# Query transposes of the first layer's late row tiles moved from TensorE to a DMA, with the half-precision split done in SBUF behind the norm

## The chip, the cores and the metric

One core of a Trainium2 chip runs the whole program. The metric is device time in microseconds (us), the median of several executions. The engines are TensorE (PE in the profile; its weight loads are PEld), VectorE (DVE), ScalarE (ACT), GpSimd (POOL) and SyncE (SP), which here does nothing but issue DMAs. Each engine runs its own instructions in order; between engines they wait on semaphores.

## What is computed

Two attention layers and two mixture-of-experts layers on x of 2 x 1024 x 256, each added to x. The first attention layer, cut to what matters here (the second has no norm of the queries, scales them by 1/8 and takes its bias from an input):

```python
xn = ln(x, g_norm)
q = (xn @ Wq).reshape(b, n, 16, 64).transpose(0, 2, 1, 3)
k, v = split(xn @ Wkv)            # one key and value head, shared by the 16 query heads
q = l2norm(q) * q_scale           # norm over the 64 numbers of a head
k = l2norm(k) * k_scale
sim = einsum('bhid,bjd->bhij', q, k) * 8 + rel_pos_bias   # and a null key, causal, masked
out = einsum('bhij,bjd->bhid', softmax(sim), v)
x = x + ln(out @ Wout, g_out)
```

## The kernel before

**Tiling.** Each attention layer goes over 8 row tiles of 128 rows. Row tile t sees t + 1 blocks of 128 keys (causal), so a late tile costs more than an early one. Within a row tile there are 8 units of 4 heads of one batch element: 64 units a layer, 128 in all, numbered u. A unit takes 4 slots, one head each; slot n = 4m + k, with k from 0 to 3. All engines run through the same loop over n, each with its part of a software pipeline. In slot n

- PE computes the scores of head n + 3 (L1741, L1742), transposes the probabilities of head n in one or two groups (L1881) and multiplies those of head n - 1 with the values (L1525 to L1527);
- DVE adds bias to the scores of head n + 2 and takes the maximum (L1327), then makes the low half `p_lo` of each transposed group of head n (L1431);
- ACT takes the exponential of head n + 1 (L899), then makes the high half `p_hi` of each group (L1006);
- POOL does small work of the norm, the null key and the outputs.

Products of near-fp32 precision are made of fp16 halves: a number is its fp16 rounding (high half) plus what is left (low half).

**The queries before.** For unit u, PE projects four heads (128 rows x 256) into the PSUM bank `aux` at k = 1 of m = u - 3. In the first layer ACT squares them into `q_sq` (L929) and copies them to `q_n` in SBUF (L932); DVE sums the squares (L1457); at k = 2 POOL makes the reciprocal norms (L678, L679) and multiplies `q_n` by them (L682, which counts up `q_nd`). At k = 3 of m = u - 2, PE transposes `q_n` in two fp32 128 x 128 turns into `aux` (L1768); ACT writes the high halves to `q_b` in two instructions (L920); DVE subtracts and writes the low halves to `q_a` in two (L1365); POOL copies the high halves from `q_b` to `q_a` (L625). `q_a` then holds high halves over low halves, and `q_b` high halves over a constant. Scores of u begin in slot 4u - 3, which waits for POOL's copy (`q_dup`).

**In the second layer** (u >= 64, where `queries_by_dma` is true) the halves are made with rows still on partitions: ACT's high half (L938) and DVE's low half (L1358) read the projection in PSUM and write them side by side to `q_16`, which is the memory of `q_n` read as fp16. SP then issues one transposing DMA per unit from `q_16` to `q_a` (L431), after DVE's low half and after the last scores of unit u - 2; POOL copies the high halves from `q_a` to `q_b` (L622), after the DMA has landed. In the last four row tiles of this layer the attention outputs are transposed by a DMA as well (L421); in the first layer PE turns them (L1848).

**The bank `aux`.** Projections, query turns, output turns and output products (`y`, L1525 to L1527 on `wo`) of the late tiles share it. `take` lets PE write there only when what was there before has been read: the `y` product at k = 0 waits for DVE's L1365 of k = 3. ACT moves `y` out (L913), and POOL adds it up (L745).

**SP's queue.** In the loop over pairs of units g it issues, in this order: the query DMAs of units 2g - 2 and 2g - 1, output DMAs, the bias of pair g (L456, for which it waits until DVE has read the bias of pair g - 2), and now and then a load of the next weights (L412).

Of the kernel before, what the change touches and what calls it, by code (L numbers as in the profile page):

```python
# [21 lines left out]
F16 = mybir.dt.float16  # L22
# [71 lines left out]
def model(nc, a, out):  # L94
# [3 lines left out]
    with ctx:  # L98
# [26 lines left out]
        q_n = sb("q_n", [P, 2, UW])  # L125
        q_16 = q_n[:, :, :].bitcast(F16).rearrange("p a (h e d) -> p a h e d", h=HU, e=2)
        q_sq = sb("q_sq", [P, HU, DH])
# [41 lines left out]
        w_nkf = sb("w_nkf", [P, KC, H])  # L169
        null_p = moe_w[:, 1536:1536 + INNER]  # L170
        null_t = sb("null_t", [P, 2, B, H])
        null_v = sb("null_v", [P, DH])
# [77 lines left out]
        def queries_by_dma(u):  # L250

            return u >= U0

# [170 lines left out]
        def turn_queries(eng, u):  # L424

            if not (u < NU and queries_by_dma(u)):
                return
            eng.wait_ge(s["q_low"], query_turns(u))
            if u >= 2:
                eng.wait_ge(s["scores"], HU * (u - 1))  # L430
            eng.dma_start_transpose(q_a[:, u % 2, :].rearrange("p (h q) -> p h q", q=P),  # L431
                                    q_16[:, u % 2, :, :, :].rearrange("p h e d -> p (h e d)")).then_inc(s_queries[u % 2], 16)

# [64 lines left out]
        def _(sp):  # L498
# [27 lines left out]
            for g in range(2, STEPS * HG):  # L526
                if g % HG == 0 and g <= 3 * HG:
                    write_table(sp, g // HG)
                turn_queries(sp, 2 * g - 2)
                turn_outputs(sp, 2 * g - 5)  # L530
                turn_queries(sp, 2 * g - 1)
                turn_outputs(sp, 2 * g - 4)
                load_bias(sp, g)
                if n_jobs < 10 and g == load_at(n_jobs) + 1:
                    load_job(sp, n_jobs)
                    n_jobs += 1
# [253 lines left out]
        def _(act):  # L790
# [80 lines left out]
            for n in range(FIRST, LAST):  # L871
# [42 lines left out]
                if k == 3 and 0 <= m + 2 < NU and not queries_by_dma(m + 2):  # L914
# [4 lines left out]
                    for e in range(2):  # L919
                        ac.activation(heads(q_b[0:DH, u % 2, :], e),  # L920
                                      first[e * DH:(e + 1) * DH, 0:UW].rearrange("p (c q) -> p c q", q=P), ACT.Copy)\
                            .then_inc(s["q_hi"], 1)
                if k == 1 and 0 <= m + 3 < NU:
                    u = m + 3
                    act.wait_ge(s["q_proj"], u + 1)
                    if u < U0:
                        if u >= 1:
                            act.wait_ge(s["q_ss"], u)
                        ac.activation(q_sq[:, :, :].rearrange("p h d -> p (h d)"), first[:, 0:UW], ACT.Square)\  # L929
                            .then_inc(s["q_sq"], 1)  # L930
                    if u < U0:
                        ac.activation(q_n[:, u % 2, :], first[:, 0:UW], ACT.Copy).then_inc(s["q_na"], 1)  # L932
                    else:
                        if query_turns(u - 2) > 0:
                            act.wait_ge(s_queries[u % 2], 16 * pair_turns(u - 2))
                        else:
                            act.wait_ge(s["q_t"], u - 1)
                        ac.activation(q_16[:, u % 2, :, 0, :], first[:, 0:UW].rearrange("p (h d) -> p h d", h=HU),  # L938
                                      ACT.Copy, scale=DH ** -0.5 / WS).then_inc(s["q_high"], 1)
# [97 lines left out]
        def _(dve):  # L1037
# [240 lines left out]
            for n in range(FIRST, LAST):  # L1278
# [76 lines left out]
                if k == 1 and U0 <= m + 3 < NU:  # L1355
                    u = m + 3
                    dve.wait_ge(s["q_high"], query_turns(u))
                    ve.scalar_tensor_tensor(q_16[:, u % 2, :, 1, :], first[:, 0:UW].rearrange("p (h d) -> p h d", h=HU),  # L1358
                                            DH ** -0.5 / WS, q_16[:, u % 2, :, 0, :], ALU.mult, ALU.subtract)\
                        .then_inc(s["q_low"], 1)  # L1360
                if k == 3 and 0 <= m + 2 < NU and not queries_by_dma(m + 2):
                    u = m + 2
# [563 lines left out]
```

## Time and profile before

| | |
|---|---|
| Time, median of 3 | 1589.85 us (1588.85 to 1589.87) |
| The profiled execution | 1590.79 us, of which the span is 1589.0 us |
| PE busy | 1416.8 us, 89% of the span |
| DVE busy | 1357.6 us, 85% |
| ACT busy | 1117.0 us, 70% |
| POOL busy | 902.1 us, 57% |
| DMA queue q1 | 105.52 MB, 23.4% of the engines' span |

Busy shares are averages over parts of different make: the first layer ends near 690 us, the second near 1240 us, and the rest are the expert layers. A busy PE is not PE at its peak, since matmuls overlap in its pipeline: the step from one start to the next tells what one costs. The rows below show late row tiles of the first layer, and two of the second for comparison.

### The profile page before, as it was taken

The numbers are of one execution on the slowest core, as the hardware profiler recorded it, in microseconds if no ns is written. First come the engines' busy times: TensorE is split into PE (matmuls) and PEld (weight loads), VectorE is DVE, ScalarE is ACT, GpSimd is POOL, SyncE is SP. The second block draws the span as 40 slices with busy tenths as digits, with TensorE's granted clock in tenths as the row PEclk, the third lists the DMA queues.
The fourth block names the chain that finished last, engine by engine and source line by source line (L and its number), as shares of the span: only waits on it lengthen the run. The fifth ranks groups of instructions, "written<-read, shape, count | busy, mean of one in ns | idle before, by whom it ended". The sixth has DMA issues, their size and how long they took to land. (4 is left out here: it accounts for less than half of the span.)

```text
span 1589.0 us, 45236 instructions
## 1 busy us (share of the span) xinstructions
PE 1416.8 (89%) x15572; PEld 1063.1 (67%) x15572; DVE 1357.6 (85%) x3565; ACT 1117.0 (70%) x2933; POOL 902.1 (57%) x1766
## 2 busy tenths in 40 slices
PE   4777878888999999977789999999999899999998
PEld 2556656666777777765667777777778566666665
DVE  6667888999999999976788998989899888888887
ACT  4566778887989998866778888888888533333332
POOL 6766778775656556577776454535343466622222
PEclk9899999999999999999999999999999999999999
DMA  5001211122211232223333234444443100000000
GB/s 161 18 29 55 83 52 55 61 68 74 81 63 73 95 107 82 65 55 58 94 98 98 78 95 106 130 97 112 124 129 103 38 27 21 1 1 1 14 14 27
DMA packets 102177, 109.08 MB, mean 69 GB/s; under 512 B 55146, under 2 KB 78784, under 8 KB 101952
## 3 DMA queue, kind: packets, MB, share of 16 engines
q1 hardware_dynamic: 100644, 105.52, 23.4%
q8 instruction: 128, 2.10, 0.6%
q10 hardware_dynamic: 1308, 0.67, 0.3%
q14 instruction: 97, 0.79, 0.2%
HBM read 91.41 MB, written 2.17 MB: 59 GB/s over the span
## 5 line engine op out<-in xcount | busy, mean ns | idle before, releaser
L1431 DVE TENSOR_TENSOR p_lo<-tp,p_hi 128x256 f16<-128x256 f32 (+3 forms) x896 | 422.2, 495 | 94.6 <-ACT p_hi L1006 88.4
L1881 PE MATMUL tp<-ident,probs 128*128 128x128 f32 x2304 | 416.8, 281 | 14.4 <-DVE p_lo L1431 12.2
L1006 ACT ACTIVATE p_hi<-tp 128x256 f16<-128x256 f32 (+3 forms) x896 | 389.8, 445 | 46.6 <-PE tp L1881 28.5
L899 ACT ACTIVATE probs<-biased,neg_max 128x256 f32<-128x256 f32 (+7 forms) x512 | 395.5, 773 | 14.4 <-DVE neg_max L1327 12.1
L1741 PE MATMUL sc<-k_a,q_a 128*128 128x512 f16 (+3 forms) x768 | 254.1, 331 | 76.3 <-DVE neg_max L1327 59.3
L1525 PE MATMUL op<-v_s,p_hi 128*128 128x64 f16 x2304 | 297.2, 194 | 18.4 <-DVE o_raw L1303 9.2
L1881 PEld LDWEIGHTS tp<-ident,probs 128*128 128x128 f32 x2304 | 263.0, 141 | 57.1 <-DVE p_lo L1431 42.7
L1527 PE MATMUL op<-v_s,p_lo 128*128 128x64 f16 x2304 | 296.8, 193 | 0.0
L1526 PE MATMUL op<-v_s,p_hi 128*128 128x64 f16 x2304 | 296.8, 193 | 0.0
L1525 PEld LDWEIGHTS op<-v_s,p_hi 128*128 128x128 f16 x2304 | 219.8, 99 | 36.7 <-DVE o_raw L1303 21.0
L1742 PE MATMUL sc<-k_b,q_b 128*128 128x512 f16 (+3 forms) x768 | 241.4, 328 | 0.0
L1526 PEld LDWEIGHTS op<-v_s,p_hi 128*128 128x128 f16 x2304 | 211.2, 98 | 9.5
L1527 PEld LDWEIGHTS op<-v_s,p_lo 128*128 128x128 f16 x2304 | 211.5, 98 | 0.0
L1327 DVE CUSTOM_DVE_ANT_0 biased<-sc,bias,neg_null 128x128 f32<-128x128 f32 (+7 forms) x256 | 205.8, 804 | 4.9 <-PE sc L1742 3.6
L1327 DVE CUSTOM_DVE_ANT_0 biased<-sc,bias,null_t 128x128 f32<-128x128 f32 (+7 forms) x256 | 205.8, 804 | 1.0
L615 POOL TENSOR_TENSOR p_lo<-probs,p_hi 128x512 f16<-128x512 f32 x80 | 92.5, 1156 | 176.6 <-ACT p_hi L869 176.6
L1741 PEld LDWEIGHTS sc<-k_a,q_a 128*128 128x128 f16 x768 | 74.9, 98 | 140.8 <-DVE neg_max L1327 86.4
L664 POOL TENSOR_TENSOR o_n<-o_raw,r_den 128x256 f32<-128x256 f32 x128 | 78.5, 613 | 140.4 <-DVE o_raw L1303 139.8
L869 ACT ACTIVATE p_hi<-probs 128x512 f16<-128x512 f32 x80 | 50.4, 630 | 130.5 <-DVE probs L1209 130.5
L863 ACT ACTIVATE biased<-sc 128x512 f32<-128x512 f32 x80 | 47.7, 596 | 91.1 <-PE sc L1527 91.1
L1197 DVE SCALAR_TENSOR_TENSOR x<-tp,comb,x 128x256 f32<-128x256 f32 x256 | 105.6, 474 | 0.0
L899 ACT ACTIVATION_READ_ACCUMULATOR probs<-biased,neg_max 128x1 f32 x512 | 99.8, 195 | 0.0
(359 smaller groups left out, 3479.3 us busy)
## 6 DMA issues: line engine op xcount, KB each, us to landing
bias<-rel_table SPq DMA_DIRECT2D x4, 2048.0 KB, 9.5
bias<-in_fside_16xSxS SPq DMA_DIRECT2D x4, 2048.0 KB, 9.0
bias<-rel_table SPq DMA_DIRECT2D x4, 1792.0 KB, 7.3
bias<-in_fside_16xSxS SPq DMA_DIRECT2D x4, 1792.0 KB, 8.8
bias<-rel_table SPq DMA_DIRECT2D x4, 1536.0 KB, 6.1
bias<-in_fside_16xSxS SPq DMA_DIRECT2D x4, 1536.0 KB, 7.6
bias<-rel_table SPq DMA_DIRECT2D x4, 1280.0 KB, 5.8
bias<-in_fside_16xSxS SPq DMA_DIRECT2D x4, 1280.0 KB, 6.8
```

Source lines behind the costliest of these rows:

```text
L615: gp.tensor_tensor(h_lo[:, en % 4, :], h_f[:, en % 2, :], h_hi[:, en % 4, :], ALU.subtract)\
L899: ac.activation(probs[:, i % 2, 0:w], biased[:, i % 2, 0:w], ACT.Exp, bias=neg_max[:, u % 2, i % HU:i % HU + 1], scale=-1.0, accum_out=row ...
L1006: ac.activation(p_hi[:, gi % 4, 0:nb * P], tp[gi % 2][:, 0:nb * P], ACT.Copy)\
L1197: ve.scalar_tensor_tensor(x_t, tp[i // 2][:, (i % 2) * D:(i % 2 + 1) * D], weight, x_t, ALU.mult, ALU.add).then_inc(f["y"], 1)
L1327: ve.tensor_tensor_reduce(out=biased[:, i % 2, 0:w], in0=sc[i % 2][:, 0:w], in1=bias[:, g % 2, i % HU, 0:w], scale=-1.0, scalar=null_of(u) ...
L1431: ve.tensor_tensor(p_lo[:, gi % 4, 0:nb * P], tp[gi % 2][:, 0:nb * P], p_hi[:, gi % 4, 0:nb * P], ALU.subtract).then_inc(s["p_lo"], 1)
L1525: te.matmul(out_, l_hi, r_hi, start=first, stop=False)
L1526: te.matmul(out_, l_hi, r_lo, start=False, stop=False)
L1527: return te.matmul(out_, l_lo, r_hi, start=False, stop=last)
L1741: te.matmul(o_, q_a[:, u % 2, cols], k_a[layer][:, bt, c0:c0 + cw], start=True, stop=False)
L1742: last = te.matmul(o_, q_b[:, u % 2, cols], k_b[layer][:, bt, c0:c0 + cw], start=False, stop=True)
L1881: last = te.transpose(tp[gi % 2][:, jj * P:(jj + 1) * P], probs[:, n % 2, (j0 + jj) * P:(j0 + jj + 1) * P], ident[:, :])
```

## The change

`queries_by_dma` becomes true from unit 32 on, so for 32 units more: those of row tiles 4 to 7 of the first layer (five to eight blocks of keys). For these units the query turns on PE (L1768), L920 on ACT, L1365 on DVE and the copy L625 on POOL go away. In their place, at k = 0 of m = u - 2, ACT makes the high half from the normed `q_n` in SBUF (after POOL's L682), DVE the low half from `q_n` and that high half, SP issues the transposing DMA, and at k = 3 POOL copies from `q_a` to `q_b`. The halves of these 32 units lie in 512 free columns of `moe_w`, since `q_n` is still their fp32 source. One weight load (the second layer's output weights, job 5) is issued three pairs later in SP's queue. The code of the second layer's units is the same but for one more wait, on DVE's low half of unit u - 2, long done.

```diff
+        q_16 = [t_.bitcast(F16).rearrange("p (a h e d) -> p a h e d", a=2, h=HU, e=2)
+                for t_ in (moe_w[:, 6656:7168], q_n[:, :, :].rearrange("p a n -> p (a n)"))]
...
         def queries_by_dma(u):
 
-            return u >= U0
+            return u >= UNITS * TILES // 2
+
+        def query_halves(u):
+
+            pair = q_16[u // U0]
+            return pair[:, u % 2, :, :, :]
...
-                if n_jobs < 10 and g == load_at(n_jobs) + 1:
+                if n_jobs < 10 and g == load_at(n_jobs) + (4 if n_jobs == 5 else 1):
...
+                if k == 0 and 0 <= m + 2 < U0 and queries_by_dma(m + 2):
+                    u = m + 2
+                    act.wait_ge(s["q_nd"], u + 1)
+                    if query_turns(u - 2) > 0:
+                        act.wait_ge(s_queries[u % 2], 16 * pair_turns(u - 2))
+                    ac.activation(query_halves(u)[:, :, 0, :], q_n[:, u % 2, :].rearrange("p (h d) -> p h d", h=HU),
+                                  ACT.Copy).then_inc(s["q_high"], 1)
...
                     if u < U0:
+                        if query_turns(u - 2) > 0:
+                            act.wait_ge(s["q_low"], query_turns(u - 2))
                         ac.activation(q_n[:, u % 2, :], first[:, 0:UW], ACT.Copy).then_inc(s["q_na"], 1)
...
+                if k == 0 and 0 <= m + 2 < U0 and queries_by_dma(m + 2):
+                    u = m + 2
+                    dve.wait_ge(s["q_high"], query_turns(u))
+                    ve.tensor_tensor(query_halves(u)[:, :, 1, :], q_n[:, u % 2, :].rearrange("p (h d) -> p h d", h=HU),
+                                     query_halves(u)[:, :, 0, :], ALU.subtract).then_inc(s["q_low"], 1)
```

**On DVE**, in the slots k = 3 and k = 0 at the start of row tile 5 (`biased` of 768 columns). Before:

```order
L1327 ISA biased,neg_max<-sc,bias,neg_null 128x768
L1327 ISA neg_max 128x1
L1365 TENSOR_TENSOR q_a<-aux,q_b 64x2x128 x2
L1431 TENSOR_TENSOR p_lo<-tp,p_hi 128x384
L1431 TENSOR_TENSOR p_lo<-tp,p_hi 128x256
L1327 ISA biased,neg_max<-sc,bias,neg_null 128x768
L1327 ISA neg_max 128x1
L1431 TENSOR_TENSOR p_lo<-tp,p_hi 128x384 x2
L1303 TENSOR_TENSOR o_raw<-op,o_null 128x256
```

In the changed kernel, where the lines are numbered anew (L1340 is the bias, L1449 `p_lo`, L1377 the low half of the queries):

```order
L1340 ISA biased,neg_max<-sc,bias,neg_null 128x768
L1340 ISA neg_max 128x1
L1449 TENSOR_TENSOR p_lo<-tp,p_hi 128x384
L1449 TENSOR_TENSOR p_lo<-tp,p_hi 128x256
L1340 ISA biased,neg_max<-sc,bias,neg_null 128x768
L1340 ISA neg_max 128x1
L1377 TENSOR_TENSOR moe_w<-q_n,moe_w 128x4x64
L1449 TENSOR_TENSOR p_lo<-tp,p_hi 128x384 x2
L1316 TENSOR_TENSOR o_raw<-op,o_null 128x256
```

The two 64-partition instructions between the bias and `p_lo` of slot k = 3 are gone, and one of 128 partitions stands between the bias and `p_lo` of slot k = 0.

**On ACT**, a unit further in row tile 5, slots k = 3 and k = 0. Before:

```order
L899 ACTIVATE probs,rows<-biased,neg_max 128x768
L920 ACTIVATE q_b<-aux 64x2x128 x2
L1006 ACTIVATE p_hi<-tp 128x384 x2
L1015 ACTIVATE p_null<-d_null 128x4
L899 ACTIVATE probs,rows<-biased,neg_max 128x768
L913 ACTIVATE y_acc<-aux 128x256
L1006 ACTIVATE p_hi<-tp 128x384 x2
```

In the changed kernel (L905 is the exponential, L1019 `p_hi`, L919 the move of `y`, L934 the high half of the queries):

```order
L905 ACTIVATE probs,rows<-biased,neg_max 128x768
L1019 ACTIVATE p_hi<-tp 128x384 x2
L1028 ACTIVATE p_null<-d_null 128x4
L905 ACTIVATE probs,rows<-biased,neg_max 128x768
L919 ACTIVATE y_acc<-aux 128x256
L934 ACTIVATE moe_w<-q_n 128x4x64
L1019 ACTIVATE p_hi<-tp 128x384 x2
```

Two instructions leave slot k = 3, and one comes into slot k = 0, behind the move of `y` and ahead of `p_hi`.

**On SP**, row tiles 4 and 5 of the first layer in the changed kernel (before, the loads of bias stand there alone):

```order
L462 DMA bias<-rel_table 128x4x640
L437 DMA_TRANSPOSE q_a<-moe_w 128x4x128 x2
L462 DMA bias<-rel_table 128x4x640
L437 DMA_TRANSPOSE q_a<-moe_w 128x4x128 x2
L462 DMA bias<-rel_table 128x4x768
```

Two query DMAs now stand ahead of each load of bias, as they do in the second layer.

## Rows read from the trace of the kernel before

**Rows 1.** Busy time by stretch; each stretch is about one row tile.
```profile
core 0: us, PE busy (x) PEld busy (x) DVE busy (x) ACT busy (x) POOL busy (x), PEclk, DMA share, GB/s
323.00:410.00 87.00, 74.32 (x928) 58.52 (x926) 80.00 (x208) 71.13 (x195) 57.33 (x120) 0.98 0.19 65
410.00:497.00 87.00, 81.12 (x1072) 65.74 (x1073) 80.60 (x190) 78.19 (x197) 54.48 (x115) 1.00 0.23 79
497.00:590.00 93.00, 89.01 (x1182) 71.38 (x1179) 87.66 (x187) 85.00 (x193) 54.42 (x115) 1.00 0.24 83
989.00:1069.00 80.00, 75.02 (x1018) 62.14 (x1015) 72.32 (x169) 67.32 (x158) 37.85 (x76) 1.00 0.45 111
1069.00:1156.00 87.00, 83.25 (x1140) 68.67 (x1137) 79.95 (x169) 74.97 (x158) 37.94 (x76) 1.00 0.43 114
```

**Rows 2.** Groups by form, 410 to 497 us: count | busy us, mean ns | idle before.
```profile
L1431 DVE TENSOR_TENSOR p_lo<-tp,p_hi 128x384 f16<-128x384 f32 x62 | 32.4, 554 | 3.4 <-ACT p_hi L1006 3.0
L1365 DVE TENSOR_TENSOR q_a<-aux,q_b 64x256 f16<-64x256 f32 x16 | 6.8, 423 | 0.8 <-ACT q_b L920 0.2
L920 ACT ACTIVATE q_b<-aux 64x256 f16<-64x256 f32 x16 | 6.0, 376 | 0.4
L745 POOL TENSOR_TENSOR y_acc<-y_acc,y_s 128x256 f32<-128x256 f32 x6 | 4.4, 727 | 0.3 <-ACT y_s L913 0.2
L1768 PE MATMUL aux<-ident,q_n 128*128 128x128 f32 x16 | 3.1, 273 | 0.0
L1525 PEld LDWEIGHTS aux<-wo,ot 128*128 128x128 f16 x16 | 1.5, 97 | 3.4 <-DVE q_a L1365 3.3
```

**Rows 3.** Timeline of DVE, one unit of row tile 5: start, us, line.
```profile
434.97 0.87 DVE L1365 TENSOR_TENSOR q_a<-aux,q_b 64x256 f16<-64x256 f32 x2
435.88 1.02 DVE L1431 TENSOR_TENSOR p_lo<-tp,p_hi 128x384 f16<-128x384 f32 x2
436.81 1.01 DVE L1327 CUSTOM_DVE_ANT_0 biased<-sc,bias,neg_null 128x768 f32<-128x768 f32 x1
```

**Rows 4.** Timeline of PE, the same unit, two pairs of neighbours.
```profile
433.47 0.38 PE L1768 MATMUL aux<-ident,q_n 128*128 128x128 f32 x2
433.69 0.49 PE L1881 MATMUL tp<-ident,probs 128*128 128x128 f32 x3
...
435.55 0.27 PE L1742 MATMUL sc<-k_b,q_b 128*128 128x256 f16 x1
...
435.90 0.28 PE L1525 MATMUL aux<-wo,ot 128*128 128x256 f16 x1
```

**Rows 5.** Instructions on `q_n` in the second layer: ns min/median/max, first and last start.
```profile
L938 ACT ACTIVATE q_n<-aux x64: 370/383/384, 662.3 to 1210.8; 128x256 f16<-128x256 f32 x64
L1358 DVE SCALAR_TENSOR_TENSOR q_n<-aux,q_n x64: 414/421/426, 663.2 to 1211.7; 128x256 f16<-128x256 f32 x64
```

**Rows 6.** A DVE subtraction's like, both inputs in SBUF (line L1251).
```profile
L1251 DVE TENSOR_TENSOR moe_w<-stage,null_k x8: 414/424/546, 340.5 to 380.9; 128x256 f32<-128x256 f32 x8
```

**Rows 7.** Timeline of DVE from 215 us.
```profile
215.56 1.14 DVE L1352 TENSOR_SCALAR xn<-x,mv,rstd 128x256 f32<-128x256 f32 x2
```

**Rows 8.** Timeline of POOL from 215 us.
```profile
215.50 0.73 POOL L745 TENSOR_TENSOR y_acc<-y_acc,y_s 128x256 f32<-128x256 f32 x1
```

**Rows 9.** Timeline of POOL, the unit of rows 3.
```profile
434.18 0.61 POOL L682 TENSOR_TENSOR q_n<-q_n,q_r 128x256 f32<-128x256 f32 x1
434.75 0.20 POOL L700 TENSOR_TENSOR d_null<-neg_max,neg_null 128x4 f32<-128x4 f32 x1
...
437.75 0.72 POOL L765 TENSOR_TENSOR x<-x,y_acc 128x256 f32<-128x256 f32 x1
```

**Rows 10.** Timeline of ACT, the unit of rows 3.
```profile
436.77 0.38 ACT L913 ACTIVATE y_acc<-aux 128x256 f32<-128x256 f32 x1 [0.20 <-PE aux L1527]
```

**Rows 11.** Query DMAs on SP's queue, all 64: issue ns min/median/max.
```profile
L431 SPq DMA_TRANSPOSE q_a<-q_n x64: 1189/1191/4740, 671.6 to 1218.2; - x64
```

**Rows 12.** The same from 916 to 1240 us, issue to landing.
```profile
DMA to landing us min/median/max: 2.4/3.1/8.5
```

**Rows 13.** The load that is issued later: KB, us to landing.
```profile
stage<-in_L_cond_Wo SPq DMA_DIRECT2D x1, 1024.0 KB, 5.6
```

More of the change, by code:

```diff
@@ L125, in model @@
         q_n = sb("q_n", [P, 2, UW])
-        q_16 = q_n[:, :, :].bitcast(F16).rearrange("p a (h e d) -> p a h e d", h=HU, e=2)
         q_sq = sb("q_sq", [P, HU, DH])
@@ L431, in turn_queries @@
             eng.dma_start_transpose(q_a[:, u % 2, :].rearrange("p (h q) -> p h q", q=P),
-                                    q_16[:, u % 2, :, :, :].rearrange("p h e d -> p (h e d)")).then_inc(s_queries[u % 2], 16)
+                                    query_halves(u).rearrange("p h e d -> p (h e d)")).then_inc(s_queries[u % 2], 16)
         def write_table(eng, r):
@@ L931, in _ @@
                     if u < U0:
+                        if query_turns(u - 2) > 0:
+                            act.wait_ge(s["q_low"], query_turns(u - 2))
                         ac.activation(q_n[:, u % 2, :], first[:, 0:UW], ACT.Copy).then_inc(s["q_na"], 1)
                     else:
[L934 to L938, printed above, removed]
+                        act.wait_ge(s_queries[u % 2], 16 * pair_turns(u - 2))
+                        act.wait_ge(s["q_low"], query_turns(u - 2))
+                        ac.activation(query_halves(u)[:, :, 0, :], first[:, 0:UW].rearrange("p (h d) -> p h d", h=HU),
                                       ACT.Copy, scale=DH ** -0.5 / WS).then_inc(s["q_high"], 1)
@@ L1357, in _ @@
                     dve.wait_ge(s["q_high"], query_turns(u))
-                    ve.scalar_tensor_tensor(q_16[:, u % 2, :, 1, :], first[:, 0:UW].rearrange("p (h d) -> p h d", h=HU),
-                                            DH ** -0.5 / WS, q_16[:, u % 2, :, 0, :], ALU.mult, ALU.subtract)\
+                    ve.scalar_tensor_tensor(query_halves(u)[:, :, 1, :], first[:, 0:UW].rearrange("p (h d) -> p h d", h=HU),
+                                            DH ** -0.5 / WS, query_halves(u)[:, :, 0, :], ALU.mult, ALU.subtract)\
                         .then_inc(s["q_low"], 1)
+                if k == 0 and 0 <= m + 2 < U0 and queries_by_dma(m + 2):
[3 more added lines that the diff above has]
+                                     query_halves(u)[:, :, 0, :], ALU.subtract).then_inc(s["q_low"], 1)
                 if k == 3 and 0 <= m + 2 < NU and not queries_by_dma(m + 2):
```

## The prediction, made before the changed kernel ran

> **What bounds the kernel now.** I read the busy time by stretch first, one row tile of the first layer per stretch, then the groups and waits inside one of them, then the timeline of one unit. In row tiles 5 and 6 of the first layer three engines are near full: in the 87 us from 410 us on PE is busy 81.1, DVE 80.6 and ACT 78.2; from 497 us on they are at 89.0, 87.7 and 85.0 of 93; POOL is at 54, and TensorE's clock is granted in full, at its upper level of 2.4 GHz [rows 1]. No engine alone is the bound: the work of a head goes round PE, DVE, ACT and DVE, with two buffers for scores, and the slowest of the three in each slot holds the others. DVE leaves least for idling that work could fill: its largest idle group is 3.4 us in front of `p_lo` [rows 2]. So what the change is worth is what it takes from DVE, and then from PE and ACT, in those four row tiles.
>
> The second layer shows what such work is worth, since it runs the same loop over as many blocks with less query work. Row tile 5 takes 80 us there and 87 us in the first layer: 7.0 us less time, with 8.3 us less of DVE, 6.1 of PE and 10.9 of ACT. For row tile 6 it is 6.0 us less time, with 7.7 of DVE, 5.8 of PE and 10.0 of ACT [rows 1]. One us of DVE work taken away gave about 0.8 us, one of PE about 1.1.
>
> **The change part by part**, per unit, of which there are 32.
>
> *DVE.* The pair L1365 holds DVE from 434.97 to the start of `p_lo` at 435.88, 0.91 us [rows 3]. The low half comes instead. The trace has no subtraction of just this kind; the same one with a PSUM source takes 0.42 [rows 5], and a two-input one with both inputs in SBUF 0.42 at the median, 0.55 at most [rows 6]. I take 0.42 and 0.05 for the step to the next instruction, as in the pair (0.91 less two times 0.42, over two). That is 0.44 less per unit, 14.1 us over 32, if nothing delays the new instruction.
>
> *The delay.* The new instruction reads two SBUF tensors; the pair it replaces, and the `p_lo` and bias instructions around it, read PSUM and one SBUF tensor. The trace shows that such a DVE instruction can be held up by POOL: two L1352 from SBUF to SBUF took 1.14 us from 215.56 on, when POOL's L745 ran from 215.50 for 0.73 [rows 7, 8]. Alone two of them would take about 0.8, so some 0.3 was lost. In the unit shown, the bias of slot k = 0 ends at 437.82 [rows 3], the new instruction would stand there, and POOL's L765 begins at 437.75 for 0.72 [rows 9]. That unit is one of two in eight that close a row tile's output; in most others L745 stands there, 0.73 long [rows 2], beginning as soon as ACT has moved `y`, by 437.15 in this unit's terms [rows 10], so that it is over by 437.9 and costs nothing or 0.1. Bounds: 0 per unit, and 0.60 if every low half starts just behind a POOL instruction of 0.73 and still has 0.29 of its own work to do (1.02 for 0.42). I take 0.1 on average, near the low end, because the eight L1251 under the same load lost 0.12 at most: 3.2 us in all.
>
> The Trainium skill, on the page "SBUF — State Buffer" (section "SBUF: two separate sides"), says that VectorE and GpSimd share one pair of ports as an exclusive lock, taken by VectorE where it has two SBUF inputs or a 2-port mode, and that the loser "fully blocks". Rows 7 and 8 agree with it, 1.14 us against 0.8; by that rule at its hardest the sum would end at the first rival below, by the timing of POOL read off in rows 9 near the forecast.
>
> *PE.* The two turns cost 0.22, from 433.47 to the next start at 433.69 [rows 4]: 7.0 us over 32. Then the wait of `y` for L1365 goes: the last scores start at 435.55 and, taken at half of the pair's 0.22, are through 0.11 later, yet `y` starts at 435.90 [rows 4], and the group's weight loads show 3.3 us of it in eight units [rows 2]. That is about 0.24 per unit, 7.7 over 32, at most; what is late next is the bias on DVE, for which PE waits anyway, so this counts only as far as DVE gets faster.
>
> *ACT.* Two L920 of 0.376 [rows 2] go, one instruction of 128 x 256 comes, at 0.383 from PSUM [rows 5]: 0.37 less, 11.8 us over 32. It moves from slot k = 3 to slot k = 0, behind the move of `y` and ahead of `p_hi`; there `p_hi` ends later by 0.38 while DVE is busy with the low half for 0.42, so DVE has nothing to wait for. If that cover is gone, each unit costs 0.38, 12 us in all (rival 2).
>
> *The added waits.* ACT waits for POOL's norm of the unit: L682 ends at 434.79 [rows 9], and the high half comes after `y` was moved, at 437.15 [rows 10]: 2.4 us to spare. What is queued behind it on ACT is `p_hi`, which DVE and PE need at once. DVE waits for ACT's high half; `p_lo` behind it needs ACT's next instruction anyway. POOL waits for the DMA before its copy, which takes as long as the old one. The low half would end near 438.3; issue to landing takes 2.4 at least, 3.1 at the median and 8.5 at most in the second layer's late tiles [rows 12], so 440.7 to 446.8. POOL gets to this unit's copy behind L700, one unit after 434.75 [rows 9], and a unit is 87/8 = 10.9 us [rows 1], so at 445.7: 5 to 4 us to spare, 1 us short at the one maximum. Queued behind POOL's copy are the null key and `o_null`, for which DVE's `o_raw` waits. Cost 0, at worst 1 us in a unit. L431 takes SP 1.19 us [rows 11]; both query DMAs stand ahead of a bias load that must wait for DVE to be through with the old bias, later than either. Cost 0.
>
> *The weight load issued later* lands in 5.6 us [rows 13]; POOL wants it some 12 slots after its new place, over 20 us at 87/32 = 2.7 a slot or a little less [rows 1]. Cost 0.
>
> **The sum.** DVE 14.1 less 3.2 gives 10.9; ACT gives 11.8; PE between 7.0 and 14.7. By the second layer's rate the 14.1 of DVE is worth 11.3. I take 12 us, 3 for each of four row tiles. From the profiled execution, 1590.8 us (a span of 1589.0 and 1.8 around it), that leads to 1578.8; the median of the runs is 0.9 lower, so the forecast is 1578.
>
> **Rivals.**
>
> 1. *POOL holds the new DVE instruction.* Each low half pays the 0.60 above: 32 times is 19.2, against 14.1 saved on DVE: 5 us slower, 1595. It decides from a mean hold of 0.44 per unit on, where DVE saves nothing. For it: rows 7 and 8, POOL at work 60% of the time [rows 1], L745 in six units of eight. Against it: L745 starts when `y` has been moved, and DVE has the bias ahead of the low half, so that most are over by then.
>
> 2. *The gain of slot k = 3 is given back in slot k = 0.* ACT has `y`, high half and two `p_hi` there, and if DVE stands still for `p_hi` the 0.38 eats most of the 0.44: 14.1 less 12 leaves 2 us, 1588. For it: 3.0 us of DVE's idle time is already in front of `p_lo` by ACT [rows 2]. Against it: DVE's own low half fills that time.
>
> 3. *More falls away.* If the whole difference to the second layer is due to the query turns and the waits they bring, it is 6 to 7 us in each of four row tiles: 26 us, 1564. Against it: the second layer also lacks the norm and the output turns.
>
> 4. *The DMA lands late* and POOL holds up `o_null` and the scores: 5 us to spare at 2.4, gone at 8.5. It would have to lose 0.5 in each of 32 units to cancel the gain (16 us, 1594). What else is in flight then is one bias load per two units, as in the second layer.
>
> **How the numbers follow.** What a measurement can tell from no change is about 0.2%, 3.2 us. The forecast, 1571 to 1585, has 0.60; rival 3, with what lies between, 0.13; rival 1 has 0.13, of which 0.06 slower and the rest partial holds (0.05 within 0.2%, 0.02 faster); rival 2 has 0.09; rival 4 has 0.05, of which 0.04 slower. Faster is 0.60 + 0.13 + 0.02: 0.75. The same is 0.05 + 0.09 + 0.01: 0.15. Slower is 0.06 + 0.04: 0.10. The range reaches from half way to rival 3 up to rival 2's 1588: 1567 to 1588, with about 0.1 left out at each end.
>
> **What would show it.** Right: row tiles 5 and 6 of the first layer shorter by about 3 us each, DVE busy there down by 3 to 4 us and PE by 2 to 3, no wait of `y` for a DVE query instruction, the low half at 0.42 to 0.55, DMAs landing within 5 us and POOL's copy not waiting for them. Wrong: a low half with a mean near 0.8 or more (rival 1), more DVE idle time in front of `p_lo` (rival 2), POOL idle until a query DMA lands (rival 4), or row tiles shorter by 5 us and more (rival 3).

## The result and the profile after

The changed kernel takes 1577.24 us (median of 4, 1576.46 to 1580.04), the kernel before 1589.86 (1588.85 to 1590.08): a ratio of 0.9925, 95% interval 0.9908 to 0.9942. The forecast was 1578. The profiled span fell from 1589.0 to 1574.8 us.

Where the time went is read first from DVE's timeline: the bias of the first head of row tile 4 and of the second layer's first head mark off the four row tiles that were changed. Before (start, us, engine, line):

```profile
323.30 0.88 DVE L1327 CUSTOM_DVE_ANT_0 biased<-sc,bias,neg_null 128x640 f32<-128x640 f32 x1
...
690.82 0.35 DVE L1327 CUSTOM_DVE_ANT_0 biased<-sc,bias,null_t 128x128 f32<-128x128 f32 x1
```

After (L1327 has become L1340):

```profile
322.06 0.87 DVE L1340 CUSTOM_DVE_ANT_0 biased<-sc,bias,neg_null 128x640 f32<-128x640 f32 x1
...
677.13 0.34 DVE L1340 CUSTOM_DVE_ANT_0 biased<-sc,bias,null_t 128x128 f32<-128x128 f32 x1
```

That is 367.5 us before and 355.1 after: 12.4 of the 14.2 us that the span lost. Worked out in the same way, from first bias to first bias, each row tile in us (each trace is one execution; single row tiles that no edit touches differ by up to 2.3 us between traces, so I compare these four and their sum):

| row tile | before | after |
|---|---|---|
| 4 | 87.2 | 83.3 |
| 5 | 86.5 | 83.2 |
| 6 | 93.4 | 90.4 |
| 7 | 100.5 | 98.2 |
| sum | 367.5 | 355.1 |

The gain is 3.9, 3.3, 3.0 and 2.3: about 3 per row tile, as forecast. About 1 of the 3.9 is not the change's. In row tile 4 of the trace before, TensorE's granted clock is at 0.50, its lower level of 1.2 GHz, for 3.4 us, after 4.9 us in which PE was busy for 2.85 (the columns are those of [rows 1]):

```profile
376.00:380.90 4.90, 2.85 (x40) 2.06 (x37) 4.01 (x10) 3.89 (x9) 2.48 (x5) 1.00 0.00 0
380.90:384.30 3.40, 3.40 (x29) 2.73 (x28) 3.27 (x9) 2.78 (x9) 1.78 (x5) 0.50 0.00 0
```

The trace after has the full clock all through these four row tiles. Among the runs below, e11 has the fall in row tile 4 and e10, which is the same there, has not: 84.1 against 83.1 us, and from that I estimate the 1. It comes and goes between traces of kernels that are alike there, so I do not count it as gained by the change.

Busy time by stretch, row tiles 5 and 6 after, answers to [rows 1]:

```profile
404.00:488.00 84.00, 78.91 (x1055) 64.55 (x1053) 78.63 (x183) 75.53 (x189) 55.67 (x118) 1.00 0.29 93
488.00:578.00 90.00, 86.17 (x1172) 70.41 (x1171) 85.92 (x179) 82.10 (x187) 54.95 (x116) 1.00 0.32 99
```

The shares are those of before: 94% PE, 94% DVE and 90% ACT in row tile 5, where they were 93, 93 and 90. The three engines lost work together (PE 2.2 and 2.8, DVE 2.0 and 1.7, ACT 2.7 and 2.9 us), and the row tile with them, so this view does not tell which engine's loss counted. The groups do more. First those of the new instructions and their neighbours in row tile 5 after (404 to 488 us, by form), as in [rows 2]:

```profile
L1449 DVE TENSOR_TENSOR p_lo<-tp,p_hi 128x384 f16<-128x384 f32 x63 | 32.8, 549 | 0.3
...
L1377 DVE TENSOR_TENSOR moe_w<-q_n,moe_w 128x256 f16<-128x256 f32 x8 | 5.1, 637 | 2.8 <-ACT moe_w L934 2.8
...
L934 ACT ACTIVATE moe_w<-q_n 128x256 f16<-128x256 f32 x8 | 3.3, 408 | 0.0
```

The low half (L1377) is not the 0.42 us that I took but 0.64, and DVE stands still for 2.8 us in front of eight of them, until ACT's high half (L934) is done. In return the idle time in front of `p_lo` has gone: 3.4 us in [rows 2], 0.3 now. Over 310 to 646 us, before:

```profile
L1431 DVE TENSOR_TENSOR p_lo<-tp,p_hi 128x384 f16<-128x384 f32 (+2 forms) x241 | 127.2, 561 | 12.5 <-ACT p_hi L1006 10.9
...
L1365 DVE TENSOR_TENSOR q_a<-aux,q_b 64x256 f16<-64x256 f32 x60 | 25.4, 423 | 2.7 <-ACT q_b L920 0.7
```

and after:

```profile
L1449 DVE TENSOR_TENSOR p_lo<-tp,p_hi 128x384 f16<-128x384 f32 (+2 forms) x248 | 131.7, 562 | 1.6 <-ACT p_hi L1019 0.2
...
L1377 DVE TENSOR_TENSOR moe_w<-q_n,moe_w 128x256 f16<-128x256 f32 x31 | 18.9, 611 | 10.6 <-ACT moe_w L934 10.0
```

The new instruction holds DVE for (18.9 + 10.6)/31 = 0.95 us a unit, idle time included. The old pair held it for (25.4 + 2.7)/30 = 0.94. So for DVE the exchange saved nothing at its own place. The 12.5 less 1.6 = 10.9 us that have gone in front of `p_lo` are idle time that moved: before, nearly all of it (8.8 of the 10.7 in row tiles 4 to 7) stood in slot k = 1, where ACT has the two copies of the projection to make, and now DVE stands idle a slot earlier, in front of the low half. All of DVE's idle gaps that the profile lists in these four row tiles add up to 18.3 us before and 17.3 after.

One unit shows both losses. DVE (in brackets: idle time before, and who ended it), answering to [rows 3]:

```profile
430.83 0.09 DVE L1340 DVE_READ_ACCUMULATOR2_ANT neg_max<- 128x1 f32 x1
431.34 0.63 DVE L1377 TENSOR_TENSOR moe_w<-q_n,moe_w 128x256 f16<-128x256 f32 x1 [0.43 <-ACT moe_w L934]
431.90 1.01 DVE L1449 TENSOR_TENSOR p_lo<-tp,p_hi 128x384 f16<-128x384 f32 x2
```

ACT, answering to [rows 10]:

```profile
430.62 0.38 ACT L919 ACTIVATE y_acc<-aux 128x256 f32<-128x256 f32 x1 [0.40 <-PE aux L1545]
430.90 0.41 ACT L934 ACTIVATE moe_w<-q_n 128x256 f16<-128x256 f32 x1
431.21 0.86 ACT L1019 ACTIVATE p_hi<-tp 128x384 f16<-128x384 f32 x2
```

POOL:

```profile
430.96 0.73 POOL L769 TENSOR_TENSOR y_acc<-y_acc,g_out 128x256 f32<-128x256 f32 x1
```

DVE is through with the bias at 430.92, but ACT has to wait for `y` and move it first, and its high half ends at 431.31. Then POOL's instruction, begun at 430.96, runs to 431.69, and the low half ends 0.28 us after it, at 431.97: the hold of [rows 7, 8], once more with some 0.28 of its own work left. Over all 32 units (ns min/median/max):

```profile
L1377 DVE TENSOR_TENSOR moe_w<-q_n,moe_w x32: 409/704/997, 310.1 to 646.3; 128x256 f16<-128x256 f32 x32
```

Two more readings. PE's scores end and `y` follows 0.11 us later, one step, where [rows 4] had 0.35:

```profile
429.66 0.27 PE L1760 MATMUL sc<-k_b,q_b 128*128 128x256 f16 x1
429.77 0.27 PE L1543 MATMUL aux<-wo,ot 128*128 128x256 f16 x1
```

This reading shows where the row tiles got shorter. I cut each unit at three marks that all versions have: the start of DVE's bias in slot k = 3, the start of `y` on PE, and the start of DVE's bias in slot k = 2, three slots on. Summed over the 31 units from m = 31 to 61, read off the starts in each trace (us):

| | before | after |
|---|---|---|
| bias of k = 3 to the start of `y` | 70.0 | 57.4 |
| of this, `y` behind the start of the last scores | 12.3 | 4.1 |
| start of `y` to the bias of k = 2 | 216.3 | 216.1 |
| bias of k = 2 to the next bias of k = 3 | 70.8 | 71.0 |

The whole gain, 12.6, lies ahead of `y`. Of it 8.2 is `y` following its scores more closely: before, it started over 0.2 us behind them in 25 of the 31 units, now in 7. The profile puts the old wait, of the weight loads of `y`, down to DVE's query pair (total us, times, longest us; 310 to 646 us):

```profile
PEld aux L1525 <- DVE q_a L1365: 11.3, 24, 1.3
```

Behind `y` the two kernels take the same time, although the new work of ACT and DVE stands there: on DVE it took the place of the old wait of k = 1. By row tile `y` moved closer to its scores by 3.7, 2.4, 1.3 and 0.8, so most where the row tile gained most.

And the query DMAs of the first layer (the last number is the median from issue to landing, us) answer to [rows 12]; POOL's copy L628 never waited for one there:

```profile
q_a<-moe_w SPq DMA_TRANSPOSE x32, 2.4
```

### The profile page after: what moved, and what is told of

Its sections match the earlier page's. It is cut to its first block and busy times, and to the rows that moved or that the text cites. A ratio compares the mean times of both kernels' runs of the same rounds, so it can differ in the third digit from the quotient of the medians.

```text
span 1574.8 us, 45071 instructions
## 1 busy us (share of the span) xinstructions
PE 1408.2 (89%) x15508; PEld 1058.7 (67%) x15508; DVE 1347.0 (86%) x3533; ACT 1105.3 (70%) x2901; POOL 903.2 (57%) x1766
## 5 line engine op out<-in xcount | busy, mean ns | idle before, releaser
L1449 DVE TENSOR_TENSOR p_lo<-tp,p_hi 128x256 f16<-128x256 f32 (+3 forms) x896 | 421.5, 494 | 84.7 <-ACT p_hi L1019 78.5
L1019 ACT ACTIVATE p_hi<-tp 128x256 f16<-128x256 f32 (+3 forms) x896 | 391.9, 445 | 50.6 <-PE tp L1899 31.8
L905 ACT ACTIVATE probs<-biased,neg_max 128x256 f32<-128x256 f32 (+7 forms) x512 | 395.3, 772 | 14.5 <-DVE neg_max L1340 12.4
L1340 DVE CUSTOM_DVE_ANT_0 biased<-sc,bias,neg_null 128x128 f32<-128x128 f32 (+7 forms) x256 | 205.4, 802 | 4.2 <-PE sc L1760 2.9
L1340 DVE CUSTOM_DVE_ANT_0 biased<-sc,bias,null_t 128x128 f32<-128x128 f32 (+7 forms) x256 | 205.5, 803 | 1.4 <-issue 0.4
L714 POOL TENSOR_TENSOR denom<-rows,p_null 128x4 f32<-128x4 f32 x128 | 25.6, 200 | 129.0 <-issue 97.0
```

Of the source, the lines that this page charges most:

```text
L905: ac.activation(probs[:, i % 2, 0:w], biased[:, i % 2, 0:w], ACT.Exp, bias=neg_max[:, u % 2, i % HU:i % HU + 1], scale=-1.0, accum_out=row ...
L1019: ac.activation(p_hi[:, gi % 4, 0:nb * P], tp[gi % 2][:, 0:nb * P], ACT.Copy)\
L1340: ve.tensor_tensor_reduce(out=biased[:, i % 2, 0:w], in0=sc[i % 2][:, 0:w], in1=bias[:, g % 2, i % HU, 0:w], scale=-1.0, scalar=null_of(u) ...
L1449: ve.tensor_tensor(p_lo[:, gi % 4, 0:nb * P], tp[gi % 2][:, 0:nb * P], p_hi[:, gi % 4, 0:nb * P], ALU.subtract).then_inc(s["p_lo"], 1)
```

## The experiments

What was open after that: the time had come out as forecast, but the account of DVE had not. Four theories of what the 12.4 us are: A, DVE's work (the prediction's); B, ACT's, whose pair of copies left the slot k = 3; C, PE's two turns; D, the wait of `y` for DVE's query pair. Each was put back as idle work, A to C alone and D on top of A. Such a run shows what the work costs in the changed kernel, whose new work at k = 0 stays; what the old work cost in the kernel before is a different question. Each run was timed in five rounds beside the kernel before (medians 1587.9 to 1588.7 us in these rounds); the column behind the ratio is the length of row tiles 4 to 7 in its trace, the last two are the stretches of the table above, up to `y` and from `y` to k = 2. Kernels that are alike in these row tiles agree there within 0.9 us (e2, e10 and e11; before and e9), so smaller differences say nothing. The clock falls in row tile 4, as above, in the traces of before, e8, e9 and e11.

| run | time, us | ratio to before, 95% | row tiles 4 to 7, us | up to `y` | `y` to k = 2 |
|---|---|---|---|---|---|
| before | 1589.86 | | 367.5 | 70.0 | 216.3 |
| the change | 1577.24 | 0.9925 (0.9908 to 0.9942) | 355.1 | 57.4 | 216.1 |
| e1, high half first | 1575.07 | 0.9917 (0.9903 to 0.9930) | 354.2 | 57.5 | 215.4 |
| e2, POOL waits | 1572.89 | 0.9904 (0.9890 to 0.9917) | 353.3 | 57.5 | 214.5 |
| e3, PE's turns back | 1579.62 | 0.9940 (0.9927 to 0.9952) | 358.1 | 60.4 | 216.2 |
| e4, DVE's pair back | 1580.58 | 0.9948 (0.9935 to 0.9962) | 358.4 | 57.4 | 219.9 |
| e5, ACT's pair back | 1581.88 | 0.9961 (0.9948 to 0.9973) | 360.3 | 57.4 | 221.1 |
| e6, e4 and the `y` wait | 1580.37 | 0.9950 (0.9937 to 0.9962) | 358.6 | 61.5 | 216.0 |
| e7, all four back | 1589.87 | 1.0011 (1.0002 to 1.0020) | 366.3 | 63.5 | 221.3 |
| e8, e1 and e2 together | 1574.76 | 0.9914 (0.9901 to 0.9928) | 353.9 | 58.5 | 214.1 |
| e9, later load alone | 1587.59 | 1.0001 (0.9993 to 1.0010) | 367.5 | 70.0 | 216.2 |
| e10, from row tile 3, with e2 | 1574.63 | 0.9926 (0.9912 to 0.9939) | 354.1 | 57.4 | 214.8 |
| e11, from row tile 2, with e2 | 1581.15 | 0.9964 (0.9951 to 0.9978) | 354.2 | 58.6 | 214.3 |

**e1: ACT makes the high half before it moves `y`.**

```diff
@@ ACT, after the exponential
+                if k == 0 and 0 <= m + 2 < U0 and queries_by_dma(m + 2):
...
+                    ac.activation(query_halves(u)[:, :, 0, :], ...).then_inc(s["q_high"], 1)
                 if k == 0 and 0 <= m - 2 < NU:
...
-                if k == 0 and 0 <= m + 2 < U0 and queries_by_dma(m + 2):   # the same lines, behind the y move
```

> The changed kernel with ACT's high half of the queries put ahead of the move of y in slot k = 0 (nothing else differs). In the changed kernel DVE's low half stood idle for 10.7 us in all until ACT's high half, and was held by POOL's addition of y, 0.62 us in the mean for 0.42. If the time follows DVE's work in the late row tiles (theory A), both go: about 16 us of DVE, of which the second layer's rate makes 0.8, less what comes back in front of p_lo: 1566 to 1572 us. If the gain came from ACT's lighter load (theory B), ACT has as much to do as in the changed kernel, and DVE's idle time moves back in front of p_lo: 1575 to 1578.

The groups of DVE, 310 to 646 us:

```profile
L1449 DVE TENSOR_TENSOR p_lo<-tp,p_hi 128x384 f16<-128x384 f32 (+2 forms) x248 | 133.3, 567 | 11.9 <-ACT p_hi L1019 9.4
...
L1377 DVE TENSOR_TENSOR moe_w<-q_n,moe_w 128x256 f16<-128x256 f32 x31 | 14.9, 479 | 1.6 <-ACT moe_w L913 1.6
```

The low half is down to 0.48 and its wait to 1.6 us, 13.0 us of DVE's time in all, and 10.3 of them reappear in front of `p_lo`, where DVE now waits for ACT. The row tiles are 0.9 shorter, no more than that scatter; the interval of the time overlaps that of the change. Making DVE's part quick gains next to nothing. That speaks for the chain `y`, high half, `p_hi` on ACT as what sets the pace in slot k = 0, in whichever order.

**e2: POOL's `y` add waits for the low half**, so that it cannot hold it.

```diff
                     pool.wait_ge(s["y_s"], u + 1)
+                    if 0 <= m + 2 < U0 and queries_by_dma(m + 2):
+                        pool.wait_ge(s["q_low"], query_turns(m + 2))
```

> The changed kernel with POOL's addition of y waiting, in the 32 units, until DVE's low half is through. If POOL's hold of the low half costs time, the low half falls from 0.62 us in the mean to about 0.45 (some units are still held by the closing instructions of a row tile): 5 us of DVE, so 1572 to 1574 us. If the hold is covered by ACT's pace (theory B) the time stays within 2 us of the changed kernel's 1577, although the low half's mean falls.

DVE's groups, 310 to 646 us:

```profile
L1451 DVE TENSOR_TENSOR p_lo<-tp,p_hi 128x384 f16<-128x384 f32 (+2 forms) x249 | 133.0, 566 | 3.5 <-ACT p_hi L1021 1.3
...
L1379 DVE TENSOR_TENSOR moe_w<-q_n,moe_w 128x256 f16<-128x256 f32 x31 | 14.7, 474 | 10.1 <-ACT moe_w L936 9.5
```

Only POOL's place was changed, and the low half fell from 611 to 474 ns: this shows that POOL's addition held it, by 0.14 us a unit on average, 4.2 us over 31. The row tiles got 1.7 us shorter, so under half of the hold was on the path. This is the fastest version run; its interval overlaps that of the change too.

**e3: PE's two turns back** in slot k = 3, into `aux`, with nothing that reads them.

```diff
+                if k == 3 and 0 <= m + 2 < U0 and queries_by_dma(m + 2):
+                    take(False)
+                    for c in range(UW // P):
+                        te.transpose(first[:, c * P:(c + 1) * P], ident[:, :], ident[:, :])
```

> The changed kernel with two fp32 128 x 128 turns of the identity back on PE at k = 3 of each of the 32 units, into the same bank, read by nobody. PE's own theory (C): 0.22 us a unit come back in full, 7 us, so 1584 us. Theories A and B, in which DVE and ACT set the pace and PE waits for them: 0 to 3 us, 1577 to 1580.

The row tiles got 3.0 us longer, all of it ahead of `y`, where 64 turns at the step of 0.11 are 7.0. So less than half of this work of PE is on the path.

**e4: DVE's pair back** in slot k = 3, two sums of 0.41 us each, by their durations as long as the old pair. They hold DVE up for less, 0.67 us from the first one's start to `p_lo` against 0.91, and nobody waits for them.

```diff
+                        if j == 0 and k == 3 and 0 <= m + 2 < U0 and queries_by_dma(m + 2):
+                            for e in range(2):
+                                ve.reduce_sum(spare[:, 2 * e:2 * e + 2], ident[:, :].unsqueeze(1).to_broadcast([P, 2, P]), AX)
                         dve.wait_ge(s["p_hi"], gi + 1)
```

> The changed kernel with two DVE instructions of about 0.41 us each (sums over 256 numbers of a constant, one SBUF input, result unused) put between the bias and p_lo at k = 3 in each of the 32 units, where the removed pair stood: 26 us of DVE. Theory A, by the second layer's rate of 0.8: 18 to 24 us slower than the changed kernel, 1595 to 1601. Theory B: DVE has idle time to give, so at most 10 us, 1580 to 1587.

DVE's groups, 310 to 646 us:

```profile
L1454 DVE TENSOR_TENSOR p_lo<-tp,p_hi 128x384 f16<-128x384 f32 (+2 forms) x246 | 129.7, 561 | 0.9
...
L1452 DVE TENSOR_REDUCE spare<-ident 128x2 f32<-128x256 f32 x60 | 22.0, 408 | 0.0
L1379 DVE TENSOR_TENSOR moe_w<-q_n,moe_w 128x256 f16<-128x256 f32 x31 | 16.5, 531 | 1.4 <-ACT moe_w L936 1.3
```

64 sums of 0.408 are 26.1 us more (21.4 at 0.67 a pair) on an engine that was 94% busy, and the row tiles got 3.3 longer, behind `y` and not ahead of it. The work went where DVE had waited: in front of the low half 1.4 us are left of 10.6, and the low half itself is held less (531 ns against 611), since DVE comes to it later. In row tile 5 DVE is now at 81.5 of 84:

```profile
404.00:488.00 84.00, 78.59 (x1046) 64.47 (x1045) 81.51 (x197) 75.19 (x189) 54.94 (x116) 1.00 0.30 93
```

Theory A falls in the form that the prediction gave it: a microsecond of DVE is worth 0.13 to 0.15 here, not 0.8.

**e5: ACT's pair back** in slot k = 3, ahead of `p_hi`, two copies of 64 x 256.

```diff
+                        if j == 0 and k == 3 and 0 <= m + 2 < U0 and queries_by_dma(m + 2):
+                            for e in range(2):
+                                ac.activation(spare2[e * DH:(e + 1) * DH, :], tp[gi % 2][0:DH, 0:UW], ACT.Copy)
```

> The changed kernel, with ACT's pair of copies per unit put back at its old place (two idle 64 x 256 copies of 0.38 us ahead of p_hi of k = 3, 24 us of ACT over 32 units; their results are not used). If ACT's lighter slot k = 3 carries the rest of the gain (theory B), row tiles 4 to 7 of the first layer get longer by 5 to 7 us in all, 1582 to 1584 against 1577. If ACT has room in that slot now, as DVE had for most of its pair, they get longer by 1 to 3 us, 1578 to 1580. If only what PE does in order counts (the query turns and the y wait, theory C with D), nothing changes beyond 1 us.

DVE's groups, 310 to 646 us:

```profile
L1454 DVE TENSOR_TENSOR p_lo<-tp,p_hi 128x384 f16<-128x384 f32 (+2 forms) x244 | 129.5, 563 | 11.8 <-ACT p_hi L1024 10.8
...
L1382 DVE TENSOR_TENSOR moe_w<-q_n,moe_w 128x256 f16<-128x256 f32 x30 | 18.1, 605 | 3.5 <-ACT moe_w L936 3.3
```

ACT's own groups, the same stretch:

```profile
L1021 ACT ACTIVATE spare<-tp 64x256 f16<-64x256 f32 x60 | 22.5, 376 | 3.3 <-PE tp L1904 2.6
...
L921 ACT ACTIVATE y_s<-aux 128x256 f32<-128x256 f32 x21 | 8.0, 381 | 0.5 <-PE aux L1550 0.3
```

5.2 us longer, the largest of the single terms. ACT has hardly any time left in front of `y` (0.5 us of idle time, 5.3 in the changed kernel). A wait in front of `p_lo` is back at about the old size, 11.8 us by ACT's `p_hi`, where before had 12.5 and the change 1.6. But it is not the old wait. Before, DVE waited two slots ahead of the query pair, in k = 1, as here:

```profile
429.75 1.02 DVE L1431 TENSOR_TENSOR p_lo<-tp,p_hi 128x384 f16<-128x384 f32 x2 [0.43 <-ACT p_hi L1006]
```

In e5 it waits in slot k = 3 itself, where the query pair stood before and hid ACT's copies:

```profile
430.15 1.02 DVE L1454 TENSOR_TENSOR p_lo<-tp,p_hi 128x384 f16<-128x384 f32 x2 [0.35 <-ACT p_hi L1024]
```

Of the waits of DVE for `p_hi` in row tiles 4 to 7, before has 8.8 us in k = 1 and none in k = 3; e5 has 11.4 in k = 3 and 0.4 in k = 1. The 5.2 us lie behind `y` (221.1 against 216.1), where before had no such time (216.3). So e5 prices two copies in the changed kernel; it does not show that their going gave 5.2. The copies also stand behind the wait for `tp`, which the old pair did not, and ACT idles there for 3.3 us.

**e6: the wait of `y` back**, on top of e4.

```diff
+                            last.then_inc(s["q_lo"], 1)        # DVE, behind the two sums
...
+                    if 0 <= m + 1 < U0 and queries_by_dma(m + 1):   # PE, ahead of y
+                        pe.wait_ge(s["q_lo"], 2 * (UNITS * TILES // 2) + query_turns(m + 1))
```

> The changed kernel with DVE's idle pair at k = 3 as in the run before, and with the product y of k = 0 waiting for that pair, as it waited for the query pair before. The pair without the wait gave 1580.6. If the wait costs what I put as its most in the prediction (0.24 us in each of 32 units, theory D), this run gives 1586 to 1588. If PE waits there for the bias of DVE anyway, so that the wait only takes its place, it gives 1580 to 1582. The wait must then be seen in front of y on PE either way; what tells the two apart is the length of row tiles 4 to 7.

The wait is there, on PE from 310 to 646 us:

```profile
L1549 PE MATMUL aux<-wo,ot 128*128 128x256 f16 x58 | 16.0, 276 | 2.7 <-DVE spare L1452 2.7
```

and it costs 0.2 us beside e4 (358.6 against 358.4), which is within the scatter, with the times alike. That does not refute theory D. The idle pair is through earlier than the old one, so only part of the old wait came back: PE's weight loads wait for it 4 times, where before had 24.

```profile
PEld aux L1549 <- DVE spare L1452: 4.0, 4, 1.0
```

Over the 31 units `y` is 8.2 us behind its scores: 4.1 in e4, 12.3 before. And this half of the wait does move the path: the stretch up to `y` is 4.1 longer than in e4 (61.5 against 57.4). The stretch behind `y` is 3.9 shorter (216.0 against 219.9), so the wait of PE took the place of what the same two sums had cost there. Of the 3.6 us that e6 costs beside the changed kernel, none lies behind `y`.

**e7: all four back.** The edits of e3, e5 and e6 together.

> PE's two turns, ACT's two copies, DVE's pair and the y wait all put back as idle work in slot k = 3, beside the new high and low half at k = 0. If the terms add (PE 3.1, DVE 3.3 as measured, ACT and the wait making up the rest of 12.5), this gives 1588 to 1592: as slow as the kernel before, and up to 3 us slower for the work that now stands at k = 0 too. If the gain comes from something that is not in this list (the queries landing otherwise, the work of POOL, the later weight load), it stays clearly below, 1580 to 1585. If the three engines hide one another (the slot is as long as the longest of them), it lies below the sum of the single runs, at 1583 to 1586.

Row tiles of 366.3, 11.2 more than the changed kernel; the single terms are 3.0 + 5.2 + 3.6 = 11.8 (e6 holds both A and D). So as costs in the changed kernel the terms nearly add. In time the run is level with before, 1.0011. It is not the kernel before put together again, though: up to `y` it has 63.5 us where before had 70.0, and behind `y` 221.3 where before had 216.3. Half of what the change gained ahead of `y` is back, and nearly as much again as a cost behind it that before did not have; the new work at k = 0 is still there too. That the sums come within 1.2 us of each other (and about 1 of these is the clock in row tile 4 of before) is in part chance.

**e8: e1 and e2 together.** Both edits above, nothing else.

> A version meant to be faster: the changed kernel with both of the earlier edits, ACT's high half ahead of the move of y, and POOL's y add waiting for the low half. Alone they gave 1575.1 and 1572.9. If what each gained is its own (the idle time of DVE in front of the low half, and the hold by POOL), together they give 1570 to 1572. If ACT's chain y, p_hi sets the slot k = 0 once DVE is through sooner, as the 13.8 us of idle time in front of p_lo in the first of them says, it gives 1573 to 1575, no better than the second alone.

No better than e2: 353.9 in the row tiles (with the clock's fall in row tile 4, which e2 does not have), 1574.76. In DVE's groups the low half is quick and unhindered, and DVE waits for ACT behind it:

```profile
L1451 DVE TENSOR_TENSOR p_lo<-tp,p_hi 128x384 f16<-128x384 f32 (+2 forms) x249 | 133.6, 565 | 12.7 <-ACT p_hi L1021 10.2
...
L1379 DVE TENSOR_TENSOR moe_w<-q_n,moe_w 128x256 f16<-128x256 f32 x32 | 14.8, 464 | 1.8 <-ACT moe_w L915 1.6
```

**e9: the later weight load alone**, in the kernel before.

```diff
-                if n_jobs < 10 and g == load_at(n_jobs) + 1:
+                if n_jobs < 10 and g == load_at(n_jobs) + (4 if n_jobs == 5 else 1):
```

> The kernel before with one edit of the change alone: the one weight load that is issued three row pairs later. The seven idle terms put back above bring the four row tiles to 366.3 us, 1.3 us short of the 367.6 of before. If the later load is worth nothing (the prediction's cost 0), this gives before's time within 1.5 us, 1587 to 1590. If the rest of the gain is due to it, 1585 to 1587, with row tile 4 or 5 shorter by about 1 us.

1.0001: the load is worth nothing, as the prediction had it.

**e10 and e11: the DMA for row tiles 3, and 2 and 3, too**, with POOL's wait of e2. For e10 (16 in place of 24 for e11):

```diff
         def queries_by_dma(u):
 
-            return u >= UNITS * TILES // 2
+            return u >= 24
```

> A version meant to be faster: the changed kernel with POOL's y add waiting for the low half, and the queries by DMA in row tile 3 as well (8 more units, each without PE's turns, two copies of ACT and a pair of DVE). If what a unit's work is worth is the same there (12.5 us over 32 units, 0.39 a unit), row tile 3 is 3.1 us shorter, 1569 to 1571. If row tile 3 is paced by something else, as its 74.3 to 75.1 us in every run so far and DVE at only 66 of 75 us busy speak for, it keeps its 74.5 and the run gives 1572 to 1574, like the run with POOL's wait alone (1572.9).

> The same with row tiles 2 and 3 (16 more units). If a unit's work is worth 0.39 us there too: 1565 to 1568. If those row tiles are paced by something else: 1571 to 1575, with both still at 74 to 75 us, and more idle time on DVE and ACT in them.

Neither gains. In e10 row tile 3 takes 76.1 us, against 74.4 in e2; its clock is at 0.50 there from 298 to 301.3 us, which it is not in e2. In e11 row tile 3 takes 74.8, and row tile 2 80.7 against 74.6. Those 6 us are one event and the slower clock behind it. POOL's timeline in e11:

```profile
229.05 0.60 POOL L628 COPY q_b<-q_a 64x512 f16<-64x512 f16 x1 [7.09 <-DMA q_a<-moe_w]
```

SP's queue there:

```profile
205.86 0.36 SPq L462 DMA_DIRECT2D bias<-rel_table  x1
226.10 0.32 SPq L446 DMA_DIRECT2D rel_table<-moe_w  x1
226.51 2.50 SPq L437 DMA_TRANSPOSE q_a<-moe_w  x2
```

The write of a table of the bias stands ahead of the query DMAs in SP's order; no query DMA could be issued before it was, at 226.10, and POOL and then PE's scores waited for the one at 226.51 (6.5 us of PE's idle time in front of L1761 in row tiles 2 and 3 are put down to POOL's copy). PE was busy for 0.88 of 4.7 us, and then its clock was granted at 0.50:

```profile
225.00:229.70 4.70, 0.88 (x7) 0.32 (x5) 1.36 (x4) 1.04 (x4) 0.60 (x1) 0.88 0.28 59
229.70:235.00 5.30, 5.29 (x36) 4.27 (x37) 1.62 (x6) 2.06 (x12) 2.50 (x7) 0.50 0.44 134
```

In row tile 3 there was no wait of `y` to take away: summed over its 8 units `y` starts 1.7 us behind its scores with PE's turns (before, the change, e2), 1.9 in e10 and 1.7 in e11. DVE has idle time there, 66 of 75 us busy in the changed kernel. Another order of SP's queue wasn't tried, since row tile 3 shows nothing to be gained behind it.

## Why the prediction was right, and where its account was not

*The size* was right: 12 us forecast, 12.4 measured in the four row tiles (about 1 of it by the clock), 3 to 4 in the earlier and 2 to 3 in the later ones. Of the signs that were to show it, PE's 2 to 3 us less (2.2 and 2.8), the vanished wait of `y`, the DMAs' landing and POOL's copy came as forecast. Two others did not: DVE lost 2.0 and 1.7 us where I had said 3 to 4, and the low half has a mean of 0.61 where I had said 0.42 to 0.55.

*The step that failed is the first one*, "what the change is worth is what it takes from DVE", with its rate of 0.8 us per us of DVE. e4 puts 26.1 us back on DVE and costs 3.3. The comparison of two layers that gave the rate had PE, ACT and DVE fall together, so it could not tell whose fall counted. That DVE had the least idle time did not make it the bound either: its idle time moved from k = 1 to k = 0 and kept its sum.

*PE, 7.0 to 14.7*, the term that I had put behind DVE's, is the one that the traces bear out. The turns are worth 3.0 of their 7.0 (e3). The wait of `y`, 7.7 "at most" and to be counted "only as far as DVE gets faster", came to 8.2, and behind `y` nothing is late in its place: that stretch is 216 us in both kernels. With 1 for the clock this makes 12.2 of the 12.6. For the turns a run shows it; for the wait it is a reading of the traces, and e6, which put half of it back and lengthened the stretch up to `y` by as much, agrees. No run put back the whole wait, so its share is not shown by experiment.

*DVE, 10.9 us*: mis-sized at its place. The instruction is 0.61 (hold of 0.19, not 0.1), and 0.34 of idle time stands in front of it, which I had put at nothing: 0.95 against the 0.91 of the pair. What I had named as cover, that DVE's low half fills ACT's time, works the other way round: DVE needs the high half first, and ACT has to wait for `y` and move it before. What the pair's going saved was not DVE's time but PE's wait for it: `y` no longer stands behind DVE's read of `aux`.

*ACT, 11.8 us*: nearly the amount (the high half takes 0.41, not 0.383, so 11.0), but only as a net of two slots, and nothing shows that it was gained. The pair costs 5.2 where e5 puts it, behind `y`; before had no such time there.

*Rivals.* 1, the hold: it is there (e2, 0.14 a unit taken away), but under half of it reaches the time. In the order that I had laid down myself both the low half and POOL's addition wait for ACT, one instruction apart, so that POOL begins 0.26 us ahead of the low half in 13 units of 32 instead of being over by then. The rule of the Trainium skill that the prediction cited ("SBUF — State Buffer", section "SBUF: two separate sides") agrees with the trace as a mechanism, 409 ns alone against 997 at most beside POOL; its hardest form, every unit held for 0.60, doesn't occur. 2, the gain given back in slot k = 0: seen in e1 and e8, where all that DVE saves there goes into waiting for `p_hi`; it takes what could be gained further, not what was gained. 3: no row tile gained 5 us or more. 4: no DMA late in the changed kernel; in e11 one was, for a reason I hadn't listed, an earlier entry of SP's queue.

*Luck.* The terms I had added up engine by engine (DVE 10.9, ACT 11.8, PE up to 14.7) are each of the size of the whole, and I took "12" because they agreed. Two of the three say nothing about where the time went. The third was right in its larger part and too large in the other, and I had made it depend on the first.

## What to carry to other kernels

In a loop that goes round several engines, each about 90% busy or more, the work taken off an engine is not the gain: work added to one engine cost 13 to 43% of its length here (3.3 of 26.1, 5.2 of 24, 3.0 of 7.0). Cut a unit at marks that both kernels share and see which stretch got shorter; here only the one ahead of `y`, where PE waited for DVE to read a shared bank. Idle work put back tells what that work costs in the changed kernel. It tells what the old work cost only if it also brings back the old waits, at the old places: the run with everything put back was as slow as before, with its time in other stretches. Work moved to a slot where another engine is the late one costs much less than its length. Before a DMA is put on a queue in order, list what stands ahead of it there at that time in every row tile, not only where it works already.

## What the hardware showed

- A DVE subtraction with both inputs in SBUF (128 x 256) took 409 ns at the least and 997 at the most beside POOL's additions of 0.73 us, 611 on average; with POOL made to wait it took 474. In the unit shown above it ended 0.28 us behind POOL's instruction, although it had started 0.35 us before that one's end. The same 0.28 shows in all 19 units in which it ends behind a POOL instruction of 0.7 us or more that was running when it began; where no POOL instruction overlaps it, it takes 409 to 426.
- The transposing DMA of 128 x 512 fp16 from SBUF to SBUF landed 2.4 us after its issue at the median of 32 (4.5 at most); during 15 of them a bias load was in flight for part of the time.
- TensorE's granted clock fell from full to 0.50 for 3.4 us after 4.9 us with PE busy for 2.85 (before, row tile 4), and for 6.8 us after the wait in e11. A score matmul of 128 x 384 took 0.50 us there, against 0.33 at full clock (both e11, L1761).
